# Low parts of the head weights on GpSimd, smaller setup loads, high products first, and new instruction orders

## The diff under test

Each head weight's low part moves from VectorE to GpSimd. The selector of the rows of a (pick) travels as extra columns of the load of a, so that one wait covers both. The transposed x comes in four loads (graph 0, graph 1, graphs 2 and 3, graphs 4 to 7) in place of two. A part of the features does its two high-by-high products first, then waits for x's low part, and waits for the weights' low part only before its last two. The masks are cut in two steps, one of them late. x plus beta moves behind the weights of layer 1 and is mixed with later steps. All orders, the banks and the products of ones are new (19 of them before and after). The core of the diff; the order tables and the banks are cut:

```diff
     "tensor": [
         ("spread_a", (0, 1, 2, 3)),
-        ("features0", (4, 5, 8, 9, 10, 25, 36, 38)),
-        ("features1", (6, 7, 11, 12, 13, 26, 40, 41)),
-        ("features2", (14, 15, 17, 19, 21, 23, 28, 35)),
...
+        ("features0", (4, 5, 14, 23, 25, 26, 62, 67)),
+        ("features1", (6, 7, 11, 16, 17, 18, 46, 60)),
+        ("features2", (8, 9, 13, 19, 20, 24, 44, 45)),
+        ("scores1", (10, 12, 15, 22, 36, 37, 50, 51)),
+        ("transpose_p1", (21, 27, 29, 39, 49, 52, 63, 66)),
+        ("values1a", (28, 31, 33, 42, 53, 59, 69, 74)),
+        ("values1b", (30, 32, 35, 43, 56, 68, 73, 91)),
...
-        ("x_hi", (0, 1, 7, 8, 9, 20, 22, 28)),
-        ("w_heads_hi", (2, 3, 4, 5)),
...
+        ("x_hi", (0, 3, 9, 10, 12, 14, 16, 20)),
+        ("w_heads_hi", (1, 2, 5, 6)),
...
-        ("x_lo", (0, 2, 9, 10, 11, 18, 27, 31)),
+        ("x_lo", (0, 4, 8, 9, 10, 11, 13, 23)),
         ("split_a", (1,)),
-        ("w_heads_lo", (3, 5, 6, 7)),
-        ("masks", (4,)),
-        ("fold_heads", (8, 12, 13, 14)),
-        ("fold_out", (15, 16, 42, 43)),
...
+        ("fold_heads", (2, 3, 6, 7)),
+        ("masks", (5,)),
+        ("scores1", (12, 15, 17, 28, 36, 38, 54, 55)),
+        ("leaky1", (14, 18, 19, 32, 42, 43, 58, 59)),
...
+        ("fold_out", (24, 25, 29, 30)),
...
+        ("late_masks", (46,)),
...
     "gpsimd": [
-        ("attn_lo", (0, 1, 2)),
-        ("x_beta", (3, 4, 5, 6, 7, 8, 9, 10)),
-        ("gat_b2", (11, 12, 13, 18, 23, 28, 31, 33)),
-        ("inverse_std0", (14, 15, 21, 22, 29, 30, 38, 39)),
-        ("inverse_std1", (16, 17, 24, 25, 32, 34, 40, 41)),
-        ("x1_bo", (19, 20, 26, 27, 35, 36, 42, 43)),
-        ("inverse_std2", (37, 44, 45, 46, 47, 48, 49, 50)),
+        ("w_heads_lo", (0, 1, 2, 3)),
+        ("attn_lo", (4, 5, 6)),
+        ("gat_b2", (7, 10, 12, 15, 23, 25, 31, 32)),
+        ("x_beta", (8, 9, 11, 14, 21, 24, 35, 36)),
+        ("inverse_std0", (13, 16, 22, 26, 33, 34, 41, 42)),
+        ("inverse_std1", (17, 18, 27, 28, 37, 38, 43, 44)),
+        ("x1_bo", (19, 20, 29, 30, 39, 40, 45, 47)),
+        ("inverse_std2", (46, 48, 49, 50, 51, 52, 53, 54)),
     ],
 }
 
...
 FILL = {
-    ("spread_a", 0): 14,
-    ("features0", 0): 5,
+    ("spread_a", 0): 9,
+    ("features0", 0): 4,
+    ("features0", 1): 2,
+    ("features2", 0): 4,
 }
...
@@ -382,10 +384,19 @@
         @block.sync
         def _(sp):
 
-            sp.dma_start(xt[:, 0:2, :, :], x_t0).then_inc(s_xt[0], 16)
+            x_parts = list(zip((0, 1, 2, 4), (1, 2, 4, 8), (x_t0, x_t1, x_t2, x_t3)))
+
+            def load_x(i):
+                first, behind, part = x_parts[i]
+                sp.dma_start(xt[:, first:behind, :, :], part).then_inc(s_xt[i], 16)
+
+            load_x(0)
             for h in range(GH):
                 sp.dma_start(w_in[:, h, :, :], w_heads[h]).then_inc(s_win[h], 16)
-            sp.dma_start(xt[:, 2:, :, :], x_t1).then_inc(s_xt[1], 16)
+                if h == 1:
+                    load_x(1)
+            load_x(2)
+            load_x(3)
             sp.dma_start(wout[:, :, 0:F], w_out).then_inc(s_wout, 16)
             sp.dma_start(ao_rows, a_out.unsqueeze(0).to_broadcast([128, 2, F])).then_inc(s_ao, 16)
             sp.dma_start(ffn_w[:, :, :, :], w_ffn).then_inc(s_ffn, 16)
@@ -419,29 +430,34 @@
 
             def features(g, c):
 
-                pe.wait_ge(s_xsplit, g + 1)
+                heads = -(-min((c + 1) * CW, HF) // F)
+                pe.wait_ge(s_xhi, g + 1)
                 if g == 0:
-
-                    pe.wait_ge(s_wlo, -(-min((c + 1) * CW, HF) // F))
+                    pe.wait_ge(s_whi, heads)
                     if c == CH - 1:
                         pe.wait_ge(s_fold, 1)
                 dst = take(f"wh{c}", g)
                 cols = slice(c * CW, (c + 1) * CW)
                 hi, lo = xt_hi[g % R_XT], xt_lo[g % R_XT]
                 for k in range(KT):
-                    mm(dst[:, 0:CW], lo[:, k, :], w_hi[:, k, cols], start=(k == 0), stop=False)
-                    mm(dst[:, 0:CW], hi[:, k, :], w_lo[:, k, cols], start=False, stop=False)
-                    last = mm(dst[:, 0:CW], hi[:, k, :], w_hi[:, k, cols], start=False, stop=(k == KT - 1))
+                    mm(dst[:, 0:CW], hi[:, k, :], w_hi[:, k, cols], start=(k == 0), stop=False)
+                pe.wait_ge(s_xsplit, g + 1)
+                for k in range(KT):
+                    mm(dst[:, 0:CW], lo[:, k, :], w_hi[:, k, cols], start=False, stop=False)
+                if g == 0:
+                    pe.wait_ge(s_wlo, heads)
+                for k in range(KT):
+                    last = mm(dst[:, 0:CW], hi[:, k, :], w_lo[:, k, cols], start=False, stop=(k == KT - 1))
                 last.then_inc(s_whmm[c], 1)
 
             def spread_a(h):
 
                 if h == 0:
-                    pe.wait_ge(s_arows, 2)
+                    pe.wait_ge(s_arows, 1)
                 dst = take("a", h)
                 for j in range(2):
                     row_of = 2 * h + j
-                    last = mm(dst[:, j * F:(j + 1) * F], pick[:, row_of:row_of + 1].to_broadcast([64, 128]), a_rows[:, :],
+                    last = mm(dst[:, j * F:(j + 1) * F], pick[:, row_of:row_of + 1].to_broadcast([64, 128]), a_rows,
                               start=True, stop=True)
                 last.then_inc(s_spreadmm, 1)
 
@@ -646,7 +662,7 @@
                 activation(w_hi[:, :, h * F:(h + 1) * F], w_in[:, h, :, :], ACT.Copy).then_inc(s_whi, 1)
 
             def x_hi(g):
-                act.wait_ge(s_xt[0 if g < 2 else 1], 16)
+                act.wait_ge(s_xt[(0, 1, 2, 2, 3, 3, 3, 3)[g]], 16)
 
                 for c in range(CH):
                     wait(act, s_whmm[c], g - R_XT + 1)
@@ -827,19 +843,17 @@
                 V.tensor_tensor(xt_lo[b][:, :, :], xt[:, g, :, :], xt_hi[b][:, :, :].bitcast(fp32),
                                 ALU.subtract).then_inc(s_xsplit, 1)
 
-            def w_heads_lo(h):
-                dve.wait_ge(s_whi, h + 1)
-                V.tensor_tensor(w_lo[:, :, h * F:(h + 1) * F], w_in[:, h, :, :],
-                                w_hi[:, :, h * F:(h + 1) * F].bitcast(fp32), ALU.subtract).then_inc(s_wlo, 1)
-
             def masks(_):
+
+                dve.wait_ge(s_adj, 16)
+                link(V.tensor_copy(adj_f[:, :], adj_i[:, :]))
+                link(V.tensor_scalar(gat_mask[:, :], adj_f[:, :], 0.0, MASKED, ALU.is_le, ALU.mult))
+
+            def late_masks(_):
 
                 dve.wait_ge(s_const_in, 16)
                 V.tensor_copy(ident_bf[:, :], ident).then_inc(s_masks, 1)
                 V.tensor_scalar(bqs[:, :], bqc, SCALE, None, ALU.mult).then_inc(s_bqs, 1)
-                dve.wait_ge(s_adj, 16)
-                link(V.tensor_copy(adj_f[:, :], adj_i[:, :]))
-                link(V.tensor_scalar(gat_mask[:, :], adj_f[:, :], 0.0, MASKED, ALU.is_le, ALU.mult))
                 V.tensor_scalar(mha_mask[:, :], adj_f[:, :], 0.0, MASKED, ALU.is_equal, ALU.mult).then_inc(s_masks, 1)
                 link(V.tensor_scalar(adj_f[:, :], adj_f[:, :], 0.0, None, ALU.not_equal))
                 link(V.reduce_max(row_ok[:, 0:1], adj_f[:, :], AX.X))
@@ -849,11 +863,9 @@
 
             def split_a(_):
 
-                dve.wait_ge(s_const_in, 16)
-                V.tensor_copy(pick[:, :], pick_in).then_inc(s_arows, 1)
                 dve.wait_ge(s_a, 16)
-                link(V.tensor_copy(a_rows[:, :], raw_a[:, :]))
-                V.tensor_tensor(a_rows[32:40, :], raw_a[32:40, :], a_rows[32:40, :].bitcast(fp32),
+                link(V.tensor_copy(a_pick[:, :], raw_a[:, :]))
+                V.tensor_tensor(a_pick[32:40, 0:F], raw_a[32:40, 0:F], a_pick[32:40, 0:F].bitcast(fp32),
                                 ALU.subtract).then_inc(s_arows, 1)
 
             def fold_heads(h):
...
 
+            def w_heads_lo(h):
+                pool.wait_ge(s_whi, h + 1)
+                P.tensor_tensor(w_lo[:, :, h * F:(h + 1) * F], w_in[:, h, :, :],
+                                w_hi[:, :, h * F:(h + 1) * F].bitcast(fp32), ALU.subtract).then_inc(s_wlo, 1)
+
...
-    a_rows = np.zeros((64, f), np.float32)
-    a_rows[0:2 * heads] = a_rows[32:32 + 2 * heads] = a["L0_gnn_a_heads"].reshape(2 * heads, f)
-    pick = np.tile(np.eye(32, 2 * heads, dtype=np.float32), (4, 1))
-    consts = [np.eye(128, dtype=np.float32), pick, columns(a["L0_gnn_b1"]), columns(a["L1_gnn_bq"]), columns(a["L1_gnn_bk"])]
+    a_rows = np.zeros((64, f + 2 * heads), np.float32)
+    a_rows[0:2 * heads, :f] = a_rows[32:32 + 2 * heads, :f] = a["L0_gnn_a_heads"].reshape(2 * heads, f)
+    a_rows[:, f:] = np.tile(np.eye(32, 2 * heads, dtype=np.float32), (2, 1))
+    consts = [np.eye(128, dtype=np.float32), columns(a["L0_gnn_b1"]), columns(a["L1_gnn_bq"]), columns(a["L1_gnn_bk"])]
```

More of the change, by code:

```diff
@@ L12 @@
         ("spread_a", (0, 1, 2, 3)),
[7 rows of a table removed]
-        ("features_out_a", (44, 47, 53, 58, 81, 84, 92, 101)),
-        ("features_out_b", (49, 50, 55, 69, 82, 86, 102, 105)),
```

(78 more changed lines are left out.)

## What the kernel has to compute

```python
# layer 0 on each graph (N = 128 nodes, F = 256), H = 4 heads
Wh = einsum('bnf,hfo->bhno', x, W)
f1 = einsum('bhno,ho->bhn', Wh, a[:, :O]); f2 = einsum('bhno,ho->bhn', Wh, a[:, O:])
e = f1[:, :, :, None] + f2[:, :, None, :]
e = where(e > 0, e, 0.01 * e); e = where(adj[None, None] > 0, e, -1e9)
h = elu(einsum('bhnm,bhmo->bhno', softmax(e), Wh))        # heads side by side: 1024 columns
out = elu(gat(h, adj, W_out, a_out))                      # the same with one head, 1024 -> 256
y = relu(out @ w1 + b1) @ w2 + b2 + out
x = layernorm(x + layernorm(y) * ln_gamma + ln_beta)
# layer 1: attention with 8 heads of 32, masked by adj, then
x = layernorm(x + attention(x) @ Wo.T + bo)
```

## Baseline

| | before |
|---|---|
| time, median of 3 runs | 179.73 us (179.43 to 180.17) |
| time of the profiled execution | 179.1 us |
| its span on the slowest core (0) | 177.3 us |
| spans of the 8 cores | 173.6 to 177.3 us |
| mean granted TensorE clock of core 0 | 0.963 |
| busy: TensorE, VectorE, ScalarE, GpSimd | 161.2, 131.5, 109.6, 37.7 us |
| load of the constants, issue to landing | 6.3 us |

### Profiler output for the unedited kernel

The page is one execution under the profiler, slowest core; times in us unless marked ns, Lnnn a source line. Parts: engine busy times, 40 slices in busy tenths (PEclk is TensorE's granted clock), DMA queues, the critical chain, the costliest instruction groups (busy, mean ns, idle before and its releaser), DMA issues.

```text
span 177.3 us, 4530 instructions; the slowest of 8 cores (173.6 to 177.3 us)
## 1 busy us (share of the span) xinstructions
PE 161.2 (91%) x1163; PEld 135.8 (77%) x1163; DVE 131.5 (74%) x397; ACT 109.6 (62%) x377; POOL 37.7 (21%) x55
## 2 busy tenths in 40 slices
PE   5779999859999999999999999999899999999860
PEld 2239999749998888879878787888787889787640
DVE  1287978998999645567975687389949996679963
ACT  3324457576998735995444724777664797967900
POOL 0000005991000000130232145114331242011112
PEclk9965999978999999999999999999999999999996
DMA  4999991000000000000000000000000001000111
GB/s 137 227 308 274 226 326 63 0 0 0 6 0 6 0 0 0 0 4 0 4 0 4 0 2 0 2 4 2 4 2 25 8 0 37 0 21 12 59 35 59
DMA packets 4600, 8.23 MB, mean 46 GB/s; under 512 B 416, under 2 KB 2784, under 8 KB 4448
## 3 DMA queue, kind: packets, MB, share of 16 engines
q1 hardware_dynamic: 4208, 7.73, 14.8%
q10 hardware_dynamic: 368, 0.20, 0.6%
HBM read 6.89 MB, written 1.05 MB: 45 GB/s over the span
## 4 chain that ended last, share of the span: by engine, by line
PE 70%; DVE 13%; issue 8%; DMA 4%; ACT 1%; DVEq 1%; POOLq 0%; ACTq 0%
PE psum L487 16%; PE psum L475 9%; PE psum L432 4%; PE psum L522 4%; PE psum L434 4%; PE psum L433 4%; DMA const<-consts 4%; PE psum L594 3%; DVE e L822 2%; PE psum L506 2%; PE psum L614 2%; PE psum L622 2%; PE psum L550 2%; PE psum L531 2%; PE psum L582 2%
## 5 line engine op out<-in xcount | busy, mean ns | idle before, releaser
L487 PE MATMUL psum<-wout,em_all 128*128 128x258 f32 x128 | 30.1, 382 | 0.0
L771 ACT ACTIVATE e_all<-psum,nb 128x128 f32<-128x128 f32 x64 | 22.6, 382 | 6.9 <-DVE nb L1023 5.1
L1110 POOL TENSOR_TENSOR rstd<-ve,neg_half 128x1 f32<-128x1 f32 x24 | 14.1, 587 | 59.8 <-DVE ve L971 59.7
L487 PEld LDWEIGHTS psum<-wout,em_all 128*128 128x128 f32 x128 | 23.5, 190 | 3.4
L432 PE MATMUL psum<-w_hi,xt_lo 128*128 128x344 f32 x48 | 17.4, 364 | 2.4 <-DVE xt_lo L827 1.4
L663 ACT ACTIVATE wh<-psum 128x344 f32<-128x344 f32 x24 | 11.0, 466 | 10.4 <-PE psum L434 10.4
L475 PE MATMUL psum<-p1t,wh 128*128 128x128 f32 x128 | 16.8, 282 | 0.2 <-ACT p1t L677 0.2
L475 PEld LDWEIGHTS psum<-p1t,wh 128*128 128x128 f32 x128 | 16.1, 198 | 0.5 <-issue 0.4
L433 PE MATMUL psum<-w_lo,xt_hi 128*128 128x344 f32 x48 | 16.4, 342 | 0.0
L434 PE MATMUL psum<-w_hi,xt_hi 128*128 128x344 f32 x48 | 16.4, 341 | 0.0
L670 ACT ACTIVATE e<-e,nm 128x128 f32<-128x128 f32 x32 | 12.6, 406 | 5.6 <-DVE nm L915 5.6
(11 more groups left out here) (128 smaller groups left out, 398.5 us busy)
## 6 DMA issues: line engine op xcount, KB each, us to landing
em_all<-w_heads SPq DMA_DIRECT2D x4, 256.0 KB, 6.8
wout<-w_out SPq DMA_DIRECT2D x1, 1024.0 KB, 12.3
xn<-x SPq DMA_DIRECT2D x1, 1024.0 KB, 15.9
out<-fin SPq DMA_DIRECT2D x8, 128.0 KB, 1.8
xt<-x_t SPq DMA_DIRECT2D x1, 768.0 KB, 9.2
ffn_w<-w_ffn SPq DMA_DIRECT2D x1, 768.0 KB, 14.9
gt<-w_attn SPq DMA_DIRECT2D x2, 256.0 KB, 12.3
row<-rows SPq DMA_DIRECT2D x1, 384.0 KB, 13.8
```

The source lines that it names most:

```text
L487: last = mm(dst, em[g % R_EM][:, t, :], wout[:, t, :], start=(t == 0), stop=(t == HT - 1))
L771: last = activation(e3[g % R_E3][:, i, :], tile(f"sc{r}", g)[:, t * N:(t + 1) * N], ACT.Exp, bias=nb3[g][:, i:i + 1], accum_out=sum3[g][:, ...
L1110: P.tensor_tensor(rstd[i][g][:, :], ve[i][g][:, :], neg_half[:, :], ALU.pow).then_inc(s_rstd[i], 1)
```

## Expected

The prediction took TensorE to bound the kernel after the ramp, so time had to be won in the setup and first graphs. Its terms, 4.3 - 1.8 + 1.0 + 1.5 = 5.0 us, gave 174.7 us, range 171.8 to 178.3 us.

## Timing with the edit

Run time went down by 3.8%.

| | before | after |
|---|---|---|
| time, median | 179.73 us (3 runs) | 172.93 us (4 runs, 172.57 to 173.34) |
| ratio | | 0.962 (95% interval 0.958 to 0.966) |
| profiled execution: its time, its slowest core's span | 179.1, 177.3 us | 172.73, 171.1 us |
| spans of the 8 cores | 173.6 to 177.3 us | 168.7 to 171.1 us |

The change made the kernel 3.8% faster, 6.8 us. The runs of the kernel before that were made beside the experiments had medians of 179.2 to 179.8 us on their chips. In some executions of the kernel before, and of its variants, two or more cores have a mean granted clock near 0.83 and take some 190 us; such executions are left out of the medians.

The account below looks back on a forecast made before the run.

Parts of the forecast that it names:

- the first feature product would start 4.3 us earlier: Setup: first high feature products start near 9 us instead of 13.35 us on TensorE; gain 4.3 us.
- 1.8 us for waits for GpSimd's low parts: First features: TensorE waits between products for head-weight low parts, ending near 10.2, 12 and 13.3 us; loss 1.8 us.
- The doubling: Setup: GpSimd's low parts take twice 1.35 us beside VectorE's folds; part of the 181.5 us case; slower given 0.08.
- the clock 1.0 us: From 12 to 16 us the clock of 0.50 cost about 1.5 us; earlier products give back about 1.0 us.
- the stretch from 30 to 50 us: TensorE idled 2.95 us there while VectorE was busy 18.72 us; VectorE's earlier, lighter start gives back 1.5 us.
- The tail and x plus beta carry no wait today and add nothing: Kernel's tail and the x plus beta additions: no wait there today, so no gain counted.
- some 3 us of new waits: Stretches full today: new orders and banks open these waits; part of the 181.5 us case; slower given 0.08.
- the sum of 5.0 us: Whole kernel: total predicted gain, 4.3 - 1.8 + 1.0 + 1.5 us, giving 174.7 us.

## Looking back

### Why the prediction was right in direction and size, and where it missed

The main cause of the 6.8 us is that the vector engine reaches the first scores earlier: at 18.2 us in place of 26.0 in the mean over the cores, 7.8 us, of which 2.0 us are given back later, so that the mean span fell by 5.8 us. The slowest core, which sets the time, gained a little more (6.2 us in the profiled executions), since its clock rose. It took three parts together. The low parts of the head weights leave its queue (with them back on the vector engine, ahead of all the folds that make the score columns, the kernel took 180.1 us, and all of the gain was gone). The rows of a no longer wait for the constants (with the selector alone back in that load it took 177.5 us). And the new orders, with their banks, bring the scores of graph 0 forward, ahead of most features and of the folds of the output weights: the changed setup in the old orders took 181.0 us, and 179.4 us with x plus beta put off too, with first scores at 25.6 and 26.2 us. Beside these, x plus beta (eight additions on GpSimd whose results are needed only later) had to go out of the way: with them in one early block again, the changed kernel took 178.2 us. Undone one by one, the low parts, the selector and the place of x plus beta cost 7.1, 4.6 and 5.3 us, together far more than the gain, so these are not shares of it. Some of each is clock: the mean granted clock of the cores was 0.990 in the changed kernel and 0.976 to 0.979 in these three. The order of the products inside a part, the four loads of x, the cut masks and the banks were not undone alone, and the low parts were not tried in a better place of the vector engine's list, where their 2.8 us of work might have cost less.

Point by point:

- The prediction said that the first feature product would start 4.3 us earlier. It started at 8.77 us, 4.6 us earlier on core 0 (4.0 in the mean over the cores). That was right, but it wasn't the number that set the gain: the first scores moved by 7.8 us.
- It took off 1.8 us for waits for GpSimd's low parts. They were 0.9 us on core 0, and 0.6 to 1.7 us over the cores. One part took 1.26 us, where the subtraction of the attention weights, from which the term was made, had 1.35. On the vector engine the same shape takes 0.69 us. The Trainium skill, in "GPSIMD Engine Reference", section "Engine selection", calls GpSimd about two times slower for elementwise operations of two inputs; 1.26 against 0.69 us, 1.8 times, agrees. The doubling that the prediction named as the strongest danger, low parts that take 2.7 us beside the vector engine's folds, did not come: they took 1.25 to 1.30 us.
- It gave the clock 1.0 us. The slowest core's span fell by 6.2 us, and that of cores at a like clock of 0.99 or more by 3.9 (one pair of cores) to 4.5 us (the means of 26 and 21 cores), so the clock gave some 1.7 to 2.3 us. This term was sized too small. It was read from one stretch of core 0, 12 to 16 us; the clock there was also below full speed from 10 to 12 and from 16 to 18 us (0.61 and 0.69). It overlaps with the earlier scores: on cores with a clock above 0.99 these moved by 6.3 us and not 7.8.
- It gave the stretch from 30 to 50 us 1.5 us. TensorE's idle time there fell by 1.0 us on core 0, at an unchanged clock of 0.91, but the stretch now holds other work, and this term can't be told from the first. What is left is one wait of 1.9 us, for a vector engine whose folds of the output weights are slowed by GpSimd: three of them take 0.91, 1.49 and 1.49 us in place of 0.41 beside the low parts of the attention weights.
- "The tail and x plus beta carry no wait today and add nothing" was the step that failed. For the wait it was true, for the time not. While GpSimd adds beta, vector operations with two operands in SBUF are held up: with the eight additions early in the changed kernel, a fold of the output weights took 0.93 us in place of 0.41. In the kernel before three leaky steps took 1.77, 1.38 and 1.21 us in place of 0.69, the first beside the attention weights' low parts, the last beside x plus beta, the second beside both; with x plus beta put off there, the first two stayed as slow and only the third fell to 0.68. The place of x plus beta is worth about 1.2 us of mean span in the old orders, and 5.3 us of time in the new ones, where the block would meet those folds. The Trainium skill has the rule in "SBUF — State Buffer", section "Who interferes with whom": a vector instruction with two SBUF inputs contends with a GpSimd instruction that reads SBUF, one with at most one SBUF input does not, outside the modes that use both ports. The trace agrees on both sides: the folds of the head weights, which read one operand from PSUM, took 0.42 us each beside GpSimd's low parts, as without them.
- The tail, put at nothing in the same step, added a little: from TensorE's last product to the end of the span core 0 went from 5.6 us (171.7 to 177.3) to 6.4 us (164.7 to 171.1).
- The new orders were counted only as a risk of some 3 us of new waits. The gain needs them: with the old orders, and what had to be fitted into them, the earlier setup brought none.

That the sum of 5.0 us came near 6.8 is in part luck. The 4.3 us of the first feature product stood in for the 7.8 us of the first scores, which need the new orders and the vector engine's shorter queue, and these were hardly counted; the clock was sized too small and x plus beta at nothing; and the 2.0 us that are given back later were left out too.

### What to carry to other kernels

Follow an early gain to the first step of the next stage, on the engine that leads there (here the first scores on the vector engine), and not to the first product: span less that start was nearly the same, 151.4 to 152.1 us, in the changed kernel and in the two that undid a part of its setup. A faster setup pays only if the lists of all engines let it through; look for what stands ahead of the next stage, and for entries that wait for a load at a fixed time. Work that nothing waits for can still cost: keep GpSimd quiet while the vector engine leads with operations of two SBUF operands. Before you compare the slowest cores of two kernels, compare cores of like granted clock, and as many as you have.

### What the runs showed of the hardware that was not expected

- Back-to-back GpSimd additions of two SBUF operands (0.89 us each) let one vector operation with two SBUF operands through for each of them: 0.87 us a piece in place of 0.35 from one start to the next. Beside GpSimd subtractions of 128x512, of which two began 1.43 us apart, the same operation came every 1.42 to 1.43 us.
- The same contention reached the setup: in the changed kernel on core 0 the vector engine's subtraction for the low rows of a, only 8x256, took 1.37 us beside GpSimd's first low part, and 0.41 us on the seven cores where that part began later.
- A long wait of TensorE can cost more than its length, and the granted clock needn't show it. With the selector back in the load of the constants, eight products behind 3.83 us of idle time took 2.04 us in place of 1.17, on a core whose granted clock fell to 0.50. On another core, behind 3.27 us of idle time, they took 2.05 us with the granted clock at 1.00 before, during and after. It is no rule: on one core of the changed kernel they took 2.04 us behind only 0.16 us of idle time, also at 1.00. What slowed them there stays open.
